# Attention stage of a macaron layer: decay sums from split rows, an fp32 output projection, queries projected first, and the state's product on 64-row halves in two banks

### Which function is being tuned?

```python
q, k = (x @ Wq), (x @ Wk)                  # 4 heads of 64
v = x @ Wv                                 # 4 heads of 128
gk = log_sigmoid(x @ Wgk + bgk) / 16       # one decay per row and head
gc = cumsum(gk)                            # inside a chunk of the rows
A = (q k^T) * exp(gc_t - gc_s), lower triangle
o_intra = A @ v
o_inter = (q * exp(gc)) @ S                # S: state, 64 x 128 per head
S = exp(gt) * S + (k * exp(gt - gc))^T @ v
o = rms_norm(o_intra + o_inter) * gnorm_w * silu(x @ Wg)
y = o @ Wo                                 # 512 -> 256, added to x
```

### What was edited?

The decay sums of a whole batch are made at once, as rows (16 rows, and again at row 32), by one matmul of 128 columns and one of 16; VectorE splits them in a high and a low part, and each tile then spreads its four rows over 128 partitions with one fp32r matmul a head against a constant selection. The projection is 4 fp32 matmuls and the low part of its input is gone. Queries are projected and copied before keys, and the value product waits for the query copies alone. The state has no zero half: its product is four matmuls of 64 rows by 128 columns, even and odd heads in different PSUM banks; the sums for the state's update share the decay sums' bank. GpSimd builds the selection instead of the split of Wo. The scaling of the first batch's rows comes one step later in the stage before.

```diff
@@ AttentionStart
     def rows(self, dve):
...
         self.aggregate(dve, 0)
+    def rest(self, dve):
         self.scale(dve, 0)
-    def rest(self, dve):
-        pass
@@ attention, GpSimd
-            pool.tensor_copy(upto_hi[:, :], upto[:, :]).then_inc(upto_done, 1)
-            pool.wait_ge(wo_scaled_done, 1)
-            pool.tensor_copy(wo_hi[:, :, :], wo_scaled[:, :, :]).then_inc(wo_hi_done, 1)
-            pool.wait_ge(wo_hi_done, 1)
-            pool.tensor_tensor(wo_lo[:, :, :], wo_scaled[:, :, :], wo_hi[:, :, :].bitcast(F32), ALU.subtract).then_inc(wo_ready, 1)
+            pool.tensor_tensor(select[:, :, :], k.ident[:, 0:BY_HEAD].unsqueeze(2).to_broadcast([P, BY_HEAD, P]),
+                               k.ident[:, LOW_AT:LOW_AT + BY_HEAD].unsqueeze(2).to_broadcast([P, BY_HEAD, P]), ALU.add
+                               ).then_inc(selected, 1)
@@ attention, VectorE
+            def cum_split(b):
+                dve.wait_ge(rows_summed, b + 1)
+                summed = k_ps[:, ROWS:ROWS + P]
+                lows = slice(LOW_AT, LOW_AT + BY_HEAD)
+                dve.tensor_copy(cum_rows[:, :], summed).then_inc(rows_hi_done, 1)
+                dve.tensor_copy(cum_col[:, :, :], k_ps[:, COL:COL + BY_HEAD].rearrange("p (t h) -> p t h", h=NH)
+                                ).then_inc(col_copied, 1)
+                dve.wait_ge(rows_hi_done, b + 1)
+                dve.tensor_tensor(cum_rows[lows, :], summed[lows, :], cum_rows[lows, :].bitcast(F32), ALU.subtract
+                                  ).then_inc(rows_split, 1)
...
-                dve.wait_ge(cum_done, n + 1)
-                dve.tensor_copy(cum_col[:, :], k_ps[:, COL:COL + NH]).then_inc(col_copied, 1)
-                dve.wait_ge(col_copied, n + 1)
+                dve.wait_ge(col_copied, b + 1)
...
-            def out_low(b, c):
-                n = GT * b + c
-                dve.wait_ge(oT_hi_done, n + 1)
-                dve.tensor_tensor(oT_lo[:, :], y_ps[:, :], oT_hi[:, :].bitcast(F32), ALU.subtract).then_inc(oT_split, 1)
@@ attention, TensorE
-                for ps, at in ((cum_ps, 256), (score_ps, 384), (v_ps, 0), (g_ps, 128)):
+                for ps, at in ((v_ps, 0), (g_ps, 128), (cum_ps, 256), (score_ps, 384)):
...
-                    pe.wait_ge(qk_copied, 4 * (b + 1))
+                    pe.wait_ge(qk_copied, 4 * b + 2)
+                if c == 0:
+                    if before(b, c, 1):
+                        pe.wait_ge(k_dec_done, n)
+                    pe.wait_ge(z_done, b + 1)
+                    pe.wait_ge(decay_done, b + 1)
+                    pe.matmul(k_ps[:, COL:COL + BY_HEAD], upto[:, :], decay[:, 0:BY_HEAD], start=True, stop=True)
+                    pe.matmul(k_ps[:, ROWS:ROWS + P], decay[:, :], upto[:, :], start=True, stop=True).then_inc(rows_summed, 1)
...
-                product(k_ps[:, COL:COL + NH], [(upto[:, :], decay[:, c, :])])
                 if c:
                     pe.wait_ge(cum_copied, n)
+                if c > 1:
+                    pe.wait_ge(state_done, states(b, c - 2))
                 for h in range(NH):
-                    last = product(cum_ps[:, h * P:(h + 1) * P],
-                                   [(part[:, c, h:h + 1].to_broadcast([P, P]), upto_hi[:, :]) for part in (decay_hi, decay_lo)])
+                    last = pe.matmul(cum_ps[:, h * P:(h + 1) * P], select[:, NH * c + h, :], cum_rows[:, :], start=True, stop=True)
...
                 if c < GT - 1:
+                    pe.wait_ge(cum_copied, n + 2)
...
-                for a in range(2):
-                    if c:
-                        pe.matmul(o_ps[:, 256 * a:256 * a + 256], q_dec[:, c % 2, a, :],
-                                  state[:, a, :, :].rearrange("p i d -> p (i d)"), start=True, stop=True,
+                for pair in ((0, 1), (2, 3)):
+                    for h in pair if c else ():
+                        of_head = slice(h % 2 * DK, (h % 2 + 1) * DK)
+                        pe.matmul(out_of(h), q_dec[of_head, c % 2, h // 2, :], state[of_head, h // 2, :], start=True, stop=True,
                                   skip_group_check=True)
...
-                product(y_ps[:, 0:D], [(o[:, h * P:(h + 1) * P], w[:, h, :]) for h in range(NH)
-                                       for o, w in ((oT_hi, wo_hi), (oT_hi, wo_lo), (oT_lo, wo_hi))]).then_inc(y_done, 1)
+                pe.wait_ge(oT_copied, GT * b + c + 1)
+                product(y_ps[:, 0:D], [(oT[:, h * P:(h + 1) * P], wo_scaled[:, h, :]) for h in range(NH)]).then_inc(y_done, 1)
...
-            pe.wait_ge(upto_done, 1)
+            pe.wait_ge(selected, 1)
             schedule(pe, slot, drain)
```

More of the change, by code:

```diff
@@ L1220, in attention @@
         wo_scaled, wgk, bgk = begun.wo_scaled, begun.wgk, begun.bgk
-        wo_hi, wo_lo = sb("wo_hi", [P, NH, D], F32R), sb("wo_lo", [P, NH, D], F32R)
         upto = sb("upto", [P, P])
@@ L1230, in attention @@
         z_log = sb("z_log", [P, GT, NH])
-        decay = sb("decay", [P, GT, NH])
+        BY_HEAD, LOW_AT = GT * NH, 32
+        decay = sb("decay", [P, P])
+        cum_rows = sb("cum_rows", [P, P], F32R)
+        select = sb("select", [P, BY_HEAD, P], F32R)
         kT = sb("kT", [P, 2, GN])
         q_pad = sb("q_pad", [P, 2, 2, GN])
-        decay_hi, decay_lo = sb("decay_hi", [P, GT, NH], F32R), sb("decay_lo", [P, GT, NH], F32R)
-        upto_hi = sb("upto_hi", [P, P], F32R)
         cum = sb("cum", [P, NH, P])
         cum_exp = sb("cum_exp", [P, 2, NH, P])
-        cum_col = sb("cum_col", [P, NH])
+        cum_col = sb("cum_col", [P, GT, NH])
         gap = sb("gap", [P, NH, P])
@@ L1250, in attention @@
         gate = sb("gate", [P, 2, NH * DV])
-        state = sb("state", [P, 2, 2, DV])
+        state = sb("state", [P, 2, DV])
         o32 = sb("o32", [P, NH * DV])
@@ L1257, in attention @@
         o_gated = sb("o_gated", [P, NH * DV])
-        oT_hi, oT_lo = sb("oT_hi", [P, NH * P], F32R), sb("oT_lo", [P, NH * P], F32R)
+        oT = sb("oT", [P, NH * P])
         cum_ps, score_ps, v_ps, g_ps = bank("cum"), bank("score"), bank("v"), bank("g")
[L1262 to L1266, removed]
+        o_ps = ctx.enter_context(nc.psum_tensor("attn_o_ps", [P, 2, 512], F32))
+        s_ps = cum_ps[:, 0:2 * DV]
+        y_ps, k_ps = bank("y"), bank("k")
+        COL, GK, ROWS = NH * DK, NH * DK + BY_HEAD, NH * DK + 2 * BY_HEAD
+        rows_summed, rows_hi_done, rows_split = sem("rows_summed"), sem("rows_hi_done"), sem("rows_split")
+        selected, loaded = sem("selected"), begun.loaded
         w_ready, vg_w_ready, xn_done = begun.w_ready, begun.vg_w_ready, begun.xn_done
@@ L1283, in attention @@
         o_swished = sem("o_swished")
-        oT_done, oT_hi_done, oT_split, y_done, y_added = (
-            sem("oT_done"), sem("oT_hi_done"), sem("oT_split"), sem("y_done"), sem("y_added"))
+        oT_done, oT_copied, y_done, y_added = sem("oT_done"), sem("oT_copied"), sem("y_done"), sem("y_added")
         block = ctx.enter_context(nc.Block())
@@ L1320, in _ @@
             pool.memset(q_pad[:, :, :, :], 0.0).then_inc(const_made, 1)
-            pool.memset(state[:, :, :, :], 0.0).then_inc(const_made, 1)
+            pool.memset(decay[:, :], 0.0).then_inc(const_made, 1)
             pool.wait_ge(const_made, 3)
@@ L1384, in log_sigmoid @@
                 dve.wait_ge(log_sig_done, b + 1)
[L1385 to L1390, removed]
+                for at in (0, LOW_AT):
+                    last = dve.tensor_scalar(decay[:, at:at + BY_HEAD], z_min[:, :, :].rearrange("p t h -> p (t h)"), 1.0 / GLN,
+                                             None, ALU.mult)
+                last.then_inc(decay_done, 1)
+            def cum_split(b):
[8 more added lines that the diff above has]
+                                  ).then_inc(rows_split, 1)
             def gaps(b, c):
                 n = GT * b + c
-                dve.wait_ge(cum_done, n + 1)
-                dve.tensor_copy(cum_col[:, :], k_ps[:, COL:COL + NH]).then_inc(col_copied, 1)
-                dve.wait_ge(col_copied, n + 1)
+                dve.wait_ge(col_copied, b + 1)
                 dve.wait_ge(cum_copied, n + 1)
@@ L1400, in gaps @@
                     dve.wait_ge(gap_exp_done, n)
-                dve.tensor_tensor(k_gap[:, :], cum[:, :, P - 1], cum_col[:, :], ALU.subtract).then_inc(k_gap_done, 1)
+                dve.tensor_tensor(k_gap[:, :], cum[:, :, P - 1], cum_col[:, c, :], ALU.subtract).then_inc(k_gap_done, 1)
                 for h in range(NH):
-                    last = dve.scalar_tensor_tensor(out=gap[:, h, :], in0=cum[:, h, :], scalar=cum_col[:, h:h + 1],
+                    last = dve.scalar_tensor_tensor(out=gap[:, h, :], in0=cum[:, h, :], scalar=cum_col[:, c, h:h + 1],
                                                     in1=causal[:, :], op0=ALU.subtract, op1=ALU.min)
@@ L1447, in update @@
                 new = s_ps[:, 0:2 * DV].rearrange("p (a d) -> p a d", a=2)
[L1448 to L1452, removed]
```

(79 more changed lines are left out.)

### What does the profiler show before the change?

How to read it: one execution, slowest core, us unless ns; L and a number is a source line. 1 busy time by engine, 2 the same in 40 slices (tenths; PEclk the granted TensorE clock), 3 DMA queues, 4 the chain that set the end, 5 groups by cost and what they waited for, 6 DMA issues and landing times. The chain is left out here.

```text
span 1244.0 us, 21983 instructions
## 1 busy us (share of the span) xinstructions
PE 1100.0 (88%) x7179; PEld 977.9 (79%) x7179; DVE 871.3 (70%) x1771; ACT 691.8 (56%) x1164; POOL 456.2 (37%) x472
## 2 busy tenths in 40 slices
PE   3799789999999699999999999857988999999991
PEld 3588779999998578878878878746887898999981
DVE  5697366666666587987987976767973666666658
ACT  5544456666666255555555566455434666666640
POOL 3202356677763311111111111121032666777520
PEclk9999899999999799999999999969999999999996
DMA  7101465666563211101101000031014566666639
GB/s 245 65 1 42 128 216 189 193 192 192 194 186 102 72 34 35 35 0 34 34 0 34 0 2 1 1 119 52 1 53 135 174 194 195 197 194 199 178 121 335
DMA packets 89737, 136.02 MB, mean 109 GB/s; under 512 B 9124, under 2 KB 58184, under 8 KB 89672
## 3 DMA queue, kind: packets, MB, share of 16 engines
q1 hardware_dynamic: 74080, 94.13, 23.6%
q0 software_dynamic: 14976, 40.91, 10.6%
q10 hardware_dynamic: 616, 0.16, 0.1%
HBM read 102.14 MB, written 33.03 MB: 109 GB/s over the span
## 5 line engine op out<-in xcount | busy, mean ns | idle before, releaser
L913 PE MATMUL ffn_out_ps<-ffn_w_hi,ffn_h_hi 128*128 128x256 f32 x880 | 255.7, 291 | 14.5 <-DVE x L640 10.5
L913 PE MATMUL ffn_out_ps<-ffn_w_hi,ffn_h_lo 128*128 128x256 f32 x880 | 251.4, 286 | 0.0
L913 PE MATMUL ffn_out_ps<-ffn_w_lo,ffn_h_hi 128*128 128x256 f32 x880 | 251.4, 286 | 0.0
L418 POOL DMA_INDIRECT ffn_rows_in<-xn_rows,slot_tokens x156 | 179.2, 1149 | 193.7 <-issue 174.5
L426 POOL DMA_INDIRECT slot_y<-ffn_rows_out,slot_outs x156 | 172.7, 1107 | 157.9 <-DVE ffn_rows_out L651 119.8
L534 ACT ACTIVATE ffn_h_hi<-ffn_h 128x512 fp32r<-128x512 f32 (+1 forms) x248 | 138.2, 585 | 115.1 <-PE ffn_out_ps L913 115.0
L618 DVE TENSOR_TENSOR ffn_h_lo<-ffn_h,ffn_h_hi 128x512 fp32r<-128x512 f32 (+1 forms) x248 | 147.1, 628 | 77.2 <-ACT ffn_h_hi L534 77.0
L913 PEld LDWEIGHTS ffn_out_ps<-ffn_w_hi,ffn_h_hi 128*128 128x128 f32 x880 | 171.3, 195 | 17.1 <-issue 9.3
L913 PEld LDWEIGHTS ffn_out_ps<-ffn_w_lo,ffn_h_hi 128*128 128x128 f32 x880 | 171.5, 195 | 0.5
L913 PEld LDWEIGHTS ffn_out_ps<-ffn_w_hi,ffn_h_lo 128*128 128x128 f32 x880 | 171.1, 194 | 0.0
L525 ACT ACTIVATE ffn_h<-ffn_hid_ps,job_b 128x512 f32<-128x512 f32 (+1 forms) x184 | 111.8, 621 | 87.4 <-PE ffn_hid_ps L900 83.0
(11 more groups left out here) (315 smaller groups left out, 2519.9 us busy)
## 6 DMA issues: line engine op xcount, KB each, us to landing
ffn_w_in<-in_rw SPq DMA_DIRECT2D x92, 512.0 KB, 3.8
attn_expert_out<-slot_y SPq DMA_DIRECT2D x8, 1024.0 KB, 5.5
combine_got<-slot_y SPq DMA_DIRECT2D x8, 1024.0 KB, 11.9
ffn_b_in<-in_rb SPq DMA_DIRECT2D x46, 128.0 KB, 4.0
x<-in_x SPq DMA_DIRECT2D x4, 1024.0 KB, 7.3
ffn_w_in<-in_sw SPq DMA_DIRECT2D x8, 512.0 KB, 3.8
xn_rows<-ffn_early SPq DMA_DIRECT2D x8, 512.0 KB, 2.9
xn_rows<-ffn_h SPq DMA_DIRECT2D x8, 512.0 KB, 2.9
```

What stands on the lines that cost most here:

```text
L418: pool.indirect_dma_start(rows_in[j.at][:, t, :], None, dram["xn_rows"], bass.IndirectOffsetOnAxis(ap=k.slot_tokens[:, j.cols + t:j.cols + ...
L913: last = pe.matmul(out_ps[:, t // 2, (t % 2) * D:(t % 2 + 1) * D], h[:, c, t * P:(t + 1) * P], w2[:, c, :], start=(c == 0 and n == 0 and t ...
```

### What were the times without the change?

| what | value |
| --- | --- |
| measured, median of 3 (lowest to highest) | 1246.4 us (1246.32 to 1248.37) |
| the profiled execution's own time | 1245.71 us |
| its span | 1244.0 us |
| granted TensorE clock in it, mean | 0.967 |
| busy over the span: PE, DVE, ACT, POOL | 88%, 70%, 56%, 37% |
| one batch of the attention, 672.00 to 715.50 us: PE busy, DVE busy, ACT busy | 42.05, 36.67, 23.84 us, clock 1.00 |
| POOL, subtraction of 128x1024 for the low part of Wo, once, from 429.27 us | 3.21 us |
| first value product of the attention begins | 440.12 us |

### What did the forecast say?

TensorE and VectorE both bound a batch; each allowed 3 to 3.8 us less, times eight about 27 us, plus 2 from the drain, with 3 lost and 1.5 regained at the start: 1219 us, 8 in 10 between 1207 and 1233.

### Did it help?

The edit saved 0.6% of the run time.

The changed kernel took 1239.71 us (median of 4 runs, 1239.28 to 1241.15), the kernel before 1247.38 us on the same chip: a ratio of 0.994, 95% interval 0.9923 to 0.9957. It is faster by 7.7 us; 27 had been forecast.

A forecast was written before the change was run, and what follows sets the result against it.

The forecast's parts named there:

- the state's product: TensorE, each tile: 64-row products on different row halves and banks overlap, -0.3 to -0.4 us for three tiles of four.
- Decay sums: TensorE, each tile: four matmuls instead of eight, -0.45 us; column form gone, about -0.14, against two small matmuls a batch.
- Projection: TensorE, each tile: four fp32 products cost 1.7 to 1.9 us against 1.4 for the old projection, +0.4.
- The waits for query copies and low part: TensorE, each batch: the 0.85 us query-copy wait and over a microsecond of low-part waits go.
- the bad case: 64-row products don't overlap, fp32 costs more, new split-row and shared-bank waits about 1 us each a slot: 1255 us; slower 0.04.
- The drain: End of the attention, behind the last batch: 2 us gained on top of the savings in the batches.
- the 3 to 3.8 forecast: Each attention batch: TensorE and VectorE both allow it to get 3 to 3.8 us shorter.
- building the selection: Start of the attention: GpSimd's selection, twice a 128x1024 that took 3.21 us, holds the first projection back about 3 us.
- the later scaling: Start of the attention: scaling the first batch's rows later gives 1.5 us back against the selection's delay.

The follow-up runs named there:

- at full height: Changed kernel with the state's product head by head in two banks, but over all 128 rows of a half-zero state; 1233.2 us, ratio 0.9881.
- grouped: Changed kernel with a tile's four 64-row state products together, then its four score products; 1228.1 us, or 1227.5 us with one start a bank.

### Why was the prediction wrong?

Forecast were 1219 us (1207 to 1233); measured 1239.7. The direction was right, the size was not. The main cause is the state's product on 64-row halves: with that part alone put back as it was, the kernel took 1230.4 us.

**The step that failed: the state's product.** The forecast was that products on different halves of the rows, in different banks, would overlap and save 0.3 to 0.4 us a tile, some 8 us. The halves do overlap: two 64-row products took 0.42 us to the next start and four took 0.64. But each change between 64-row and 128-row products stops TensorE for about 0.2 us, and the change alternates them pair by pair. Behind a 64-row pair two score products took 0.64 us, behind a full-height pair 0.44 to 0.45. So the part did not save 0.35 us a tile: it cost 0.19 put alone into the kernel before, and 0.21 by what came back when it was taken out of the changed kernel, in 24 tiles 4.6 to 5 us. The Trainium skill states the rule in "TensorEngine Tiling (Array Packing)", Key Properties: changing the tiling mode, not just the tile, drains TensorE; the trace agrees, with about 0.2 us a change. The argument came from the four products of the state's update, on halves of the columns, that took 0.59 us. That row showed the overlap and not the way in and out, which falls on its neighbours: the state product behind it took 0.53 us and the next one 0.43.

**It brought a second cost, for which the forecast had no term.** In three batches of the changed kernel the granted clock fell to 1.2 GHz during the query projection, 1.5 us each, 4.6 us in all, each time right behind a stretch with the state and score products of two tiles and the decay logits. With the state's product at full height, undone, or grouped (four kernels) there is no such stretch; with the projection undone there are three, and with the state's part alone on the kernel before there is one. That the alternating 64-row products bring it is shown only as far as one profile of each kernel can. The mean granted clock of all executions points the same way, but its ranges overlap: 0.961 (0.958 to 0.963) in the changed kernel, 0.964 (0.960 to 0.968) with the state's part put back. How the stops lead to it was not tried. Whether a batch is hit also varies inside one execution.

**This is the main cause of the small gain.** With only the state's part put back as it was, the kernel took 1230.4 us, 0.9869 of the kernel before instead of 0.994, about 9 us of the 20 missing, and it lies in the forecast range. Another 8 are the saving that was booked and never came: by estimate, (0.35 + 0.19) x 24 = 13 us on TensorE and 4.6 on the clock make 17.6. With the same 64-row products in another order, all four of a tile and then the four scores, it took 1227.5 us (0.9808), still above the 1219 forecast.

**The other terms held in sum, in part by luck.** Decay sums: counted -0.45 and -0.14 us a tile; keys turned, column sums and decay sums went from 1.29 to 0.61 us, -0.68. Projection: counted +0.4; it took 1.54 us where the old one had 1.50 (not 1.4), the value product behind it 0.19 longer and the scores ahead of it 0.09, so about +0.3. An fp32 product of 256 columns was put at 0.47 us; by these starts it is 0.43. The waits for query copies and low part were 5.9 and 9.8 us and went to nothing and 1.9. Over a microsecond a batch was counted for the low part, but 4.0 of its 9.8 us lay in the drain, and a middle batch had 0.80. The wait for the gated output rose from 4.3 to 8.3 us, as TensorE now comes to it earlier than VectorE has it; in a middle batch from 0.52 to 1.10. No term stood for that. The new waits feared in the bad case, on split rows and on the shared bank, came to 0.2 us. The drain gave 2.4 us, with 2 counted (12.2 to 9.8 us from the turning of the last tile but one to the end of the last projection). An undisturbed middle batch fell from 47.1 to 45.4 us; add 3 x 0.54 = 1.6 us for the state's part and it is 3.3, inside the 3 to 3.8 forecast. That it fits so well is luck in part: the decay sums gave 0.1 us a tile more than counted and the projection cost 0.1 less, which made up for most of what the two waits took.

**The start was worse than counted.** About 1.5 us net loss was forecast: 3 us for building the selection, 1.5 back from the later scaling of the first rows. It was 2.5 us (18.21 against 15.75 from GpSimd's first instruction to the first value product). The 3 us for the selection came, though it took 3.60 us and not the 6.4 estimated: TensorE's program waits for it ahead of the decay logits, and these began 6.65 us after GpSimd's first instruction instead of 3.63. They don't read the selection; the first products that do are the decay sums, behind the value products. A wait put there was not tried; by estimate it is worth under 2 us, as VectorE's split is the next to come. For the selection also held up VectorE, whose cast grew from 0.80 to 3.81 us. VectorE was done at 435.36 us, and the projections that read its output began at 437.21, behind the decay logits, so that cost nothing here. The clock took another 0.5 us: 7.80 us for the first projections of queries and keys instead of 7.26, more of them at 1.2 GHz. Queries first gave 1.1 back: 0.36 us from the end of these projections to the value product instead of 1.45. The later scaling gave nothing: from the first addition of expert outputs to GpSimd's first instruction it was 12.88 us before and 12.87 after, so VectorE's order there was on nobody's path.

The stage ahead of the attention blurs single profiles: its end, in eight profiles of nearly the same code, lies between 423.2 and 429.3 us. The changed kernel's profile is 2.8 us later there than that of before, which is why its span fell by 6.4 us only, while the attention from the first value product on fell by 11.9.

### What carries over to other kernels?

Before cutting a matmul to half the rows, count the changes of shape that it puts into TensorE's order, not only the products: here an overlapped pair of fp32 products of 128 columns saved about 0.2 us, and the way in and out cost 0.3 to 0.4. Put all products of one shape together; where PSUM sums meet that order, start the accumulation once a bank. When another engine builds a constant, let each engine wait for it at its first use and not at its start (here TensorE lost 3 us so; the other way was not tried). When a row is taken as evidence for an overlap, read the starts of its neighbours as well.

### What did the runs show of the hardware?

- **Overlap of halves.** In the changed kernel four records of a state pair span 0.49 us with a mean of 323 ns, so their starts lie (0.49 - 0.32) / 3 = 0.06 us apart; a score pair of before (0.61 us, 278 ns) has 0.11. No run put both products on the same half, so that it takes different halves is not shown.
- **Clock with a busy engine.** The granted clock fell from 2.4 to 1.2 GHz after a stretch in which TensorE was marked busy for 7.50 of 7.50 us. A busy mark is no proof that the clock holds.
- **GpSimd against VectorE.** Whichever VectorE instruction met the selection paid: in the changed kernel the cast (3.81 us, 0.80 before), in the kernel with the state's part undone the subtraction behind it, while the cast was through in 0.69 us:

```profile
426.28 0.69 DVE L1366 CAST attn_xT_hi<-attn_xT 128x1024 fp32r<-128x1024 f32 x1 [7.55 <-ACT attn_xT L1550]
427.01 4.51 DVE L1368 TENSOR_TENSOR attn_xT_lo<-attn_xT,attn_xT_hi 128x1024 fp32r<-128x1024 f32 x1
```

There GpSimd's selection ran from 426.40 us for 4.03 us. The Trainium skill says in "GPSIMD Engine Reference", Key points, that GpSimd shares its SBUF interfaces with VectorE; the trace agrees. The subtraction, 1.23 us in the changed kernel, took 4.51 here: it lost 3.3 us of the 3.4 in which it ran beside the selection.
